# Causal scores, mask and weighing by halves of a 128-token chunk, with another order of the work

**Profiler page.** One profiled execution on the slowest core, in us unless ns is written; L12 is line 12 of the kernel. 1 busy time (PEld: TensorE's weight loads), 2 busy tenths in 40 slices (PEclk: granted clock), 3 DMA queues, 4 the chain that ended last, 5 costly groups with the idle time before them and its releaser, 6 DMA issues.

```text
span 41.6 us, 1217 instructions; the slowest of 8 cores (40.4 to 41.6 us)
## 1 busy us (share of the span) xinstructions
PE 36.7 (88%) x433; PEld 28.1 (68%) x433; DVE 26.6 (64%) x86; ACT 20.2 (49%) x56; POOL 19.1 (46%) x40
## 2 busy tenths in 40 slices
PE   1999999999999999999799999999999897976400
PEld 1241798778899544689588989898989674853200
DVE  0000606128998899889969999492747499877600
ACT  0009444532760079999999430647262656171300
POOL 4820050985199999999369200005050634034000
PEclk9999999999999999999999999999999999999995
DMA  0279689989500000000000000000000000003021
GB/s 0 12 172 321 77 240 263 278 252 329 217 16 0 0 0 0 0 0 16 0 8 8 0 0 16 0 0 0 16 0 0 0 0 0 8 10 116 0 82 44
DMA packets 2310, 2.60 MB, mean 62 GB/s; under 512 B 384, under 2 KB 1792, under 8 KB 2304
## 3 DMA queue, kind: packets, MB, share of 16 engines
q1 hardware_dynamic: 1584, 1.72, 16.8%
q10 hardware_dynamic: 720, 0.80, 6.8%
HBM read 2.26 MB, written 0.26 MB: 61 GB/s over the span
## 4 chain that ended last, share of the span: by engine, by line
PE 84%; DVE 4%; issue 3%; ACT 2%; DVEq 0%
PE bank L835 10%; PE bank L700 10%; PE bank L790 8%; PE bank L841 6%; PE bank L855 6%; PE bank L782 5%; PE bank L737 5%; PE bank L745 5%; PE bank L753 4%; PE bank L762 3%; PE bank L796 3%; PE bank L866 2%; PE bank L822 2%; ACT y_t L376 2%; PE bank L705 2%
## 5 line engine op out<-in xcount | busy, mean ns | idle before, releaser
L257 POOL TENSOR_TENSOR sgr<-sg,rstd 128x256 f32<-128x256 f32 x3 | 1.8, 616 | 7.9 <-DVE rstd L567 7.9
L547 DVE TENSOR_TENSOR probs<-bank,causal 128x512 f32<-128x512 f32 x8 | 5.0, 682 | 0.4 <-PE bank L782 0.4
L700 PE MATMUL bank<-const-bfloat16-1.0 128*128 128x512 bf16 x10 | 4.2, 576 | 0.8 <-PEq L1015 0.8
L835 PE MATMUL bank<-v_o,probs 128*64 128x33 f32 x128 | 4.5, 224 | 0.0
L835 PEld LDWEIGHTS bank<-v_o,probs 128*64 128x64 f32 x128 | 4.1, 138 | 0.3 <-issue 0.2
L790 PE MATMUL bank<-wvg,x1t_o 128*128 128x512 f32 x8 | 3.6, 592 | 0.0
L264 POOL TENSOR_TENSOR xb<-x,mu_b 128x128 f32<-128x128 f32 x4 | 1.8, 454 | 3.8 <-DVE x L589 3.8
L855 PE MATMUL bank<-wo_t,y_t 128*128 128x128 f32 x16 | 2.7, 288 | 0.6 <-ACT y_t L376 0.6
L198 POOL TENSOR_TENSOR xm_o<-x_o,bn_o 128x256 f32<-128x256 f32 x2 | 1.2, 615 | 4.3 <-DVE bn_o L457 4.3
L449 DVE TENSOR_SCALAR neg_im<-front_im_t 128x128 f32<-128x128 f32 x1 | 0.2, 227 | 4.3 <-DMA front_im_t<-front_im 4.3
L347 ACT ACTIVATE v_o<-bank,iv_o 128x256 f32<-128x256 f32 x4 | 1.7, 471 | 2.7 <-PE bank L790 2.7
(11 more groups left out here) (132 smaller groups left out, 95.0 us busy)
## 6 DMA issues: line engine op xcount, KB each, us to landing
tab_p<-keys_pre SPq DMA_DIRECT2D x1, 512.0 KB, 8.9
x_p<-x_pre SPq DMA_DIRECT2D x1, 256.0 KB, 6.4
wvg<-w_vg SPq DMA_DIRECT2D x1, 256.0 KB, 7.7
cos_sin<-turns ACTq DMA_DIRECT2D x1, 256.0 KB, 9.1
out<-res SPq DMA_DIRECT2D x4, 64.0 KB, 1.6
wqk<-w_qk ACTq DMA_DIRECT2D x1, 192.0 KB, 6.6
front_im_t<-front_im ACTq DMA_DIRECT2D x1, 128.5 KB, 3.5
front_re_t<-front_re SPq DMA_DIRECT2D x1, 128.0 KB, 3.3
```

The lines of the kernel that those rows point to most:

```text
L257: tt(sgr[:, t, :, :], sg[:, t, :, :], rstd[:, t, :].rearrange("p (h o) -> p h o", o=1).to_broadcast([128, HEADS, VAL]), ALU.mult).then_inc ...
L547: tt(probs[:, pair, r, :, :, :], ps_sc[pair][r].rearrange("p (t f i) -> p t f i", t=2, f=2), causal[:].rearrange("p (o u i) -> p o u i", o ...
L700: mm(ps[:], bright[:, 0:128], bright, start=True, stop=True)
L835: mm(ps_o[t][i:i + QUERIES, h * VA:(h + 1) * VA], probs[:, pair, r, n, f, i:i + QUERIES], v_o[:, t, h, :], start=(h == 0), stop=True, skip ...
```

**Starting point.**

| what | us |
|---|---|
| median of 3 runs | 43.17 (42.95 to 43.27) |
| the profiled execution's own time | 43.3 |
| its span, slowest core (first to last instruction) | 41.6 |
| all cores' spans | 40.4 to 41.6 |
| busy: TensorE matmuls / VectorE / ScalarE / GpSimd | 36.7 / 26.6 / 20.2 / 19.1 |
| share of TensorE in the chain that ended last | 84% |
| granted TensorE clock, share of full speed, 0 to 35 us / 35 to 41.6 us | 1.00 / 0.93 |
| steps of one chunk behind o: sum of squares, weights, root, inverse, copy of transposed y | 0.42, 0.17, 0.21, 0.20, 0.37 |

**Computes.**

```python
qr = q * cos + rotate_every_two(q) * sin          # 8 heads, keys of 16
kr = k * cos + rotate_every_two(k) * sin
qk = einsum('bhij'...) (qr, kr) * mask            # mask[i, j] = 0 where j > i, decay below
qk = qk / clip(abs(qk.sum(-1)), 1)
out = qk @ v                                      # values of 32
out = out * rsqrt(mean(out * out, -1) + eps)
out = (silu(x @ wg) * out) @ wo
```

**Modification.** Chunks are split into halves of 64 tokens. The block of late keys with early queries is all zero and is no longer computed. The block of early keys with late queries needs no mask: ScalarE copies it out of PSUM (`off`), and VectorE masks only the two blocks on the diagonal (`diag`), two banks in one instruction. In every odd chunk the two halves are swapped, in the tables, the input and the output, so that the strips of two chunks lie on different partitions. The weighing takes two 64x64 diagonal blocks per head, and the off-diagonal block behind the product with the state. o is multiplied by the gate on VectorE first and then by the head's scale on GpSimd, for all four chunks (before: the scale first, on GpSimd, for three of them, and both on VectorE for the last). All PSUM banks are one tensor and newly assigned, and the lists of all four compute engines have another order; the second call of `keep_warm`, two matmuls, is gone.

```diff
             def scores(pair):
@@
                 for n in range(2):
-                    cols = slice((2 * pair + n) * CHUNK, (2 * pair + n + 1) * CHUNK)
+                    first = (2 * pair + n) * CHUNK
+                    early, late = first + n * HALF, first + HALF - n * HALF
                     for f in range(2):
                         for r in range(4):
-                            rows = slice(32 * r, 32 * r + 32)
-                            last = mm(ps_sc[pair][r][:, (2 * n + f) * CHUNK:(2 * n + f + 1) * CHUNK],
-                                      k_t[rows, f, cols], qcs[rows, f, cols], start=True, stop=True)
+                            rows, bank = slice(32 * r, 32 * r + 32), ps_sc[pair][r]
+                            both = bank[rows_early[n], n * CHUNK + f * HALF:n * CHUNK + f * HALF + 2 * CHUNK].rearrange(
+                                "p (two c) -> p two c", two=2)[:, :, 0:HALF]
+                            mm(both, k_t[rows, f, early:early + HALF], qcs[rows, f, first:first + CHUNK], start=True,
+                               stop=True)
+                            last = mm(bank[rows_late[n], diag_col(n, f):diag_col(n, f) + HALF],
+                                      k_t[rows, f, late:late + HALF], qcs[rows, f, late:late + HALF],
+                                      start=True, stop=True)
@@
             def weigh(t):
-                pe.wait_ge(s_pr[pair], 4)
+                pe.wait_ge(s_pr[pair], 2)
                 pe.wait_ge(s_v, t + 1)
                 pe.wait_ge(s_vones, 1)
                 for h in range(HEADS):
                     f, r = divmod(h, QUAD)
-                    for i in range(0, CHUNK, QUERIES):
-                        mm(ps_o[t][i:i + QUERIES, h * VA:(h + 1) * VA], probs[:, pair, r, n, f, i:i + QUERIES],
-                           v_o[:, t, h, :], start=(h == 0), stop=True, skip_group_check=True)
+                    j, s, cols = r // 2, slot[pair][r], slice(h * VA, (h + 1) * VA)
+                    mm(ps_o[t][early, cols], diag[early, pair, j, s, n, f, :], v_o[early, t, h, :], start=(h == 0),
+                       stop=True, skip_group_check=True)
+                    last = mm(ps_o[t][late, cols], diag[late, pair, j, s, n, f, :], v_o[late, t, h, :], start=(h == 0),
+                              stop=True, skip_group_check=True)
+                last.then_inc(s_weighed, 1)
@@ across(t), behind the products with the state
+                pe.wait_ge(s_of[pair], 2)
+                pe.wait_ge(s_weighed, t + 1)
+                for h in range(HEADS):
+                    f, r = divmod(h, QUAD)
+                    last = mm(ps_o[t][late, h * VA:(h + 1) * VA], off[early, pair, r // 2, slot[pair][r], f, :],
+                              v_o[early, t, h, :], start=False, stop=True, skip_group_check=True)
@@ VectorE
-            def masked(pair, r):
-                tt(probs[:, pair, r, :, :, :], ps_sc[pair][r].rearrange("p (t f i) -> p t f i", t=2, f=2),
-                   causal[:].rearrange("p (o u i) -> p o u i", o=1, u=1).to_broadcast([128, 2, 2, CHUNK]), ALU.mult
-                   ).then_inc(s_pr[pair], 1)
+            def masked(pair, j):
+                tt(diag[:, pair, j, :, :, :, :].rearrange("p s n f i -> p s n (f i)"),
+                   two_banks(pair, j)[:, :, :, 0:CHUNK],
+                   causal[:].rearrange("p (s n f) i -> p s n (f i)", s=1, n=1).to_broadcast([128, 2, 2, CHUNK]),
+                   ALU.mult).then_inc(s_pr[pair], 1)
@@ ScalarE, four calls
+            def off_diagonal(pair, j):
+                act.wait_ge(s_pr[pair], j + 1)
+                copy(off[:, pair, j, :, :, :].rearrange("p s f i -> p s (f i)"), two_banks(pair, j)[:, :, 0, CHUNK:2 * CHUNK]
+                     ).then_inc(s_of[pair], 1)
@@ VectorE, then GpSimd
             def gated(t):
-                dve.wait_ge(s_sgr, t + 1)
-                tt(heads(y[:, t, :]), heads(ps_o[t][:, OUT])[:, :, 0:VAL], sgr[:, t, :, :], ALU.mult).then_inc(s_y, 1)
+                tt(og[:, t, :, :], heads(ps_o[t][:, OUT])[:, :, 0:VAL], sg[:, t, :, :], ALU.mult).then_inc(s_og, 1)
+            def gated_scaled(t):
+                pool.wait_ge(s_og, t + 1)
+                pool.wait_ge(s_rstd, t + 1)
+                tt(heads(y[:, t, :]), og[:, t, :, :],
+                   rstd[:, t, :].rearrange("p (h o) -> p h o", o=1).to_broadcast([128, HEADS, VAL]),
+                   ALU.mult).then_inc(s_y, 1)
@@ TensorE's list, first part: keep_warm gone, another order
             matrix_centered()
-            keep_warm(2, b[7])
@@ TensorE's list from the scores on
-            pe.wait_ge(s_tcp, 1)
-            pe.wait_ge(s_tsp, 1)
-            scores(0)
...
-            moments()
...
-            scores(1)
-            pe.wait_ge(s_pr[0], 2)
-            state_before()
-            weigh(0)
-            across(0)
-            state_on(0)
-            weigh(1)
-            state_on(1)
-            across(1)
-            state_on(2)
-            weigh(2)
-            across(2)
-            y_transposed(0)
-            weigh(3)
-            across(3)
-            out_projection(0)
+            scores(0)
+            pe.wait_ge(s_tcp, 1)
+            pe.wait_ge(s_tsp, 1)
+            pe.wait_ge(s_tcp, 2)
+            pe.wait_ge(s_tsp, 2)
+            scores(1)
+            pe.wait_ge(s_pr[0], 1)
+            pe.wait_ge(s_of[0], 1)
+            moments()
+            weigh(0)
+            pe.wait_ge(s_of[0], 2)
+            weigh(1)
+            state_before()
+            weigh(2)
+            state_on(0)
+            across(0)
+            state_on(1)
+            across(1)
+            across(2)
+            state_on(2)
+            weigh(3)
+            across(3)
+            y_transposed(0)
+            y_transposed(1)
+            out_projection(0)
+            y_transposed(2)
+            out_projection(1)
+            x2_transposed(0)
+            out_projection(2)
+            y_transposed(3)
```

More of the change, by code:

```diff
@@ L8 @@
 HEADS, KEY, VAL = 8, 16, 32
-CHUNK = 128
+CHUNK, HALF = 128, 64
 HALVES = CORES // BATCHES
@@ L85, in macaron_kernel @@
         sd3, rs3 = sb("sd3", [128, OWN]), sb("rs3", [128, OWN])
[L87 to L103, removed]
+        psum = ctx.enter_context(nc.psum_tensor("psum", [128, 8 * 512], fp32))
@@ new lines, in macaron_kernel @@
+        b = [psum[:, 512 * n:512 * n + 512] for n in range(8)]
+        ps_a, ps_b, ps_h, ps_m = b[0][:, 0:D], b[2][:, 0:D], b[3][:, 0:D + 1], b[5][:, 0:D + 1]
+        ps_g, ps_st = b[2][:, 0:D], b[5][:, 0:HEADS * VA]
+        ps_xto = [b[1][:, 0:256], b[4][:, 0:256]]
+        ps_zo = [b[6][:, 0:2 * (D + 1)], b[1][:, 0:2 * (D + 1)]]
+        ps_x1to = [b[2][:, 0:256], b[5][:, 0:256]]
+        ps_ko = [b[5][:, 0:256], b[3][:, 0:256]]
+        ps_xtp = [b[7][:, 0:256], b[0][:, 0:256]]
+        ps_zp = [b[3][:, 0:256], b[4][:, 0:256]]
@@ new lines, in macaron_kernel @@
+        ps_x1tp = [b[0][:, 0:256], b[2][:, 0:256]]
+        ps_kp = [b[6][:, 0:256], b[0][:, 0:256]]
+        ps_q = [b[7][:, 0:512], b[4][:, 0:512]]
+        ps_kt = [b[5][:, 0:512], b[1][:, 0:512]]
+        ps_sc = [[b[2][:], b[3][:], b[4][:], b[5][:]], [b[6][:], b[7][:], b[0][:], b[1][:]]]
+        ps_vg = [b[0][:], b[2][:], b[7][:], b[4][:]]
+        ps_o, ps_y = [b[3], b[4], b[2], b[6]], [b[7], b[0], b[1], b[5]]
+        rows_early, rows_late = [slice(0, HALF), slice(HALF, CHUNK)], [slice(HALF, CHUNK), slice(0, HALF)]
@@ L104, in macaron_kernel, with diag_col, two_banks @@
+        sc_bank = [[2, 3, 4, 5], [6, 7, 0, 1]]
+        slot = [[int(sc_bank[p][r] > sc_bank[p][r ^ 1]) for r in range(QUAD)] for p in range(2)]
+        def diag_col(n, f):
+            return 2 * CHUNK * n + f * HALF
+        def two_banks(pair, j):
+            lo, hi = sorted(sc_bank[pair][2 * j:2 * j + 2])
+            return psum[:].rearrange("p (s n c) -> p s n c", s=8, n=2)[:, lo:hi + 1:hi - lo, :, :]
         OUT, AFTER = slice(0, HEADS * VA), slice(HEADS * VA, HEADS * VA + D)
@@ L141, in macaron_kernel @@
         s_sc = [sem("scores0"), sem("scores1")]
-        s_pr = [sem("probs0"), sem("probs1")]
+        s_pr = [sem("diagonal0"), sem("diagonal1")]
+        s_of = [sem("off_diagonal0"), sem("off_diagonal1")]
+        s_weighed = sem("weighed")
         s_vg_ps, s_v, s_sg, s_st_ps, s_st, s_o = (
             sem(n) for n in ("vg_in_psum", "v", "silu", "state_in_psum", "state", "o"))
-        s_osq, s_den, s_ms, s_w8, s_root, s_rstd, s_sgr, s_og, s_y = (
-            sem(n) for n in ("o_squares", "den", "o_sums", "w8", "root", "rstd", "gate_scaled", "gated", "y"))
+        s_osq, s_den, s_ms, s_w8, s_root, s_rstd, s_og, s_y = (
+            sem(n) for n in ("o_squares", "den", "o_sums", "w8", "root", "rstd", "gated", "y"))
         s_yt_ps, s_yt, s_wo, s_x2, s_xb2, s_bn3, s_mv3, s_sd3, s_rs3, s_x2t_ps, s_x2t, s_f2, s_res = (
@@ L181, in constants_set @@
                                         ).then_inc(s_center, 1)
```

(127 more changed lines are left out.)

131 lines of the change are left out of this document (47 added, 84 removed).

**Predicted.** TensorE was taken to bound the stretch, with 84% of the chain of waits. Terms of −2.2 and +1.4 us summed to −0.8 us: predicted 42.3 us, range 40.9 to 43.9.

**Effect.** New time over old: 1.187, so slower.

| | before | changed |
|---|---|---|
| median, us | 43.22 (42.95 to 43.34, 4 runs) | 51.82 (51.22 to 52.79, 4 runs) |
| ratio to before | | 1.187, 95% interval 1.18 to 1.194 |
| spans of the eight cores in the profiled execution, us | 40.4 to 41.6 | 44.3 to 45.8, and one of 49.5 |

The change makes the kernel 8.6 us slower. Two things stand in the spans: seven cores are some 4 us longer (45.2 us in the mean, against 41.0 over all eight before), and one is another 4 us longer than those.

The account below looks back on a forecast made before the run.

Parts of the forecast that it names:

- the strongest case made against it: Neither scores nor weighing overlap, +2.0 and +1.0, and ScalarE's copies come late for the first weighing: 44.0 us.
- the price of three half matmuls for two whole ones: Weighing: 24 half-row matmuls per chunk for 16; free if overlapping, +0.5 per chunk if not; taken +0.25, four times: +1.0 us.
- The scores: Score matmuls: twice as many, in half-width weights, +0.2 us per pair of chunks, +0.4 us in all.
- Scores ahead of the earlier keys: Scores start before the earlier keys' products, so most of the 1.13 us between 19.55 and 20.68 goes: −0.9 us.
- the filling matmuls: The two filling matmuls at 7.94 us on the path go: −0.4 us.
- A late copy on ScalarE: ScalarE's four added copies of about 0.4 us count only if ScalarE ends a wait of the weighing.
- The tail: Last o to last output projection: about 3.2 us instead of 4.6, with projections 0 and 1 moved behind; counted −0.9 us.
- Off the path: VectorE's masks fall from 5.0 to about 2.8 us; counts only if VectorE ends a wait of the weighing.

**Why the prediction was wrong.**

Predicted were 42.3 us, within 40.9 to 43.9, and 51.8 were measured. The direction was wrong, and even the strongest case made against it, 44.0 us, fell 7.8 us short. (The terms add up to −0.8 us and so to 42.4 rather than 42.3; nothing hangs on it.)

**The main cause.** The block of early keys with late queries costs TensorE 32 matmuls of its own, of 64 rows and 64 columns each. On cores at full clock they take 4.2 us, one behind the other; and the weighing with 64 rows throughout lets the clock of some core fall to 1.2 GHz, which sets the time of the slowest core another 4 us higher. Without these 32 matmuls the changed kernel took 43.82 us against 44.32 of the kernel before on the same chip, which is no clear difference. With the same matmuls at full rows it took 47.72 us against 43.03, and that +4.7 us is the matmuls with the rest of the change; with the 64 rows of the change it took 51.68 us, which is +4.0 us for the clock. Together they are the 8.6 us.

**The step that failed first: the price of three half matmuls for two whole ones.** The prediction took +0.25 us per chunk, between nothing (they overlap) and +0.5 (half as many again), +1.0 in all. Measured was +1.05 per chunk, less 0.06 in two of the four, +4.1 in all. It was wrong to price a small matmul by the mean of the old ones, 66 ns. The prediction named the condition, that two matmuls on different rows and columns overlap, but did not look for the neighbour that each of these eight has. In the old weighing neighbours used different 64 columns and overlapped in pairs, so 66 ns was half of what one of them occupies its columns for. The eight of the off-diagonal block all use the same rows and the same columns and have nothing to overlap with: 131 ns each. Three runs show it: 8 such matmuls added to the kernel before took 1.05 us; with 128 rows each they took 1.05 us too; and when those of two chunks were taken in turn, on different columns, 16 took 1.05 us. The Trainium skill, "TensorEngine Tiling (Array Packing)", section "Key Properties", says that different tiles can load weights and multiply in parallel. The pair taken in turn agrees: 66 ns for 131. The same section says that a change of the tiling mode drains the engine; no run here isolates that.

**The diagonal blocks.** The prediction left open that halving the rows might pay. It hardly did: the diagonal blocks of two chunks took from 24.19 to 26.17 us, 0.99 us each, those of the other two 1.05 us, as before, and an instruction of 64 rows took 220 ns against 223 of 128 rows. Halving the rows saved next to nothing; fewer columns were not tried.

**The clock.** The prediction had no term for it, as the kernel before had 0.97 or more on all cores. In the changed kernel core 1 fell from 1.00 to 0.50 at 31 us, amid a stretch in which TensorE was busy throughout, and stayed there until beyond 44 us; its span was 49.5 us and that of the other cores about 45.2. Of eight executions of the changed kernel, seven had one to three cores with a mean clock of 0.85 to 0.89; only one such core was traced. With 128 rows in the same matmuls, in the same order and time, none of 32 cores in four executions was under 0.98. The Trainium skill, "TensorE: Matmul & The Clock Gate", Part 1, lays the gate to how busy the engine has lately been; the trace has it fall without idle time, so here busy time alone did not keep the clock, and using all rows did. On another chip, in the executions traced, it did not fall to half ahead of the last 2 us with eight half-row matmuls per chunk added between the full-row ones of the kernel before, nor in the changed kernel without its off-diagonal block; it did, for some 3 us, when the off-diagonal blocks of two chunks were taken in turn. This points to a long weighing with half rows throughout, but the changed kernel itself was not run on that chip, so it is not shown. Nor was it tried whether the extra rows help by their number, by the shape of the array that goes with them or by the values in them.

**The scores.** Twice the matmuls were to cost +0.4 us. From the first score to the end of the last there were about 2.26 us, against 1.17 + 1.10 before: nothing. Here the two matmuls of a head write different columns and the next head has other rows, so each has a neighbour to overlap with.

**Scores ahead of the earlier keys, −0.9 us; the filling matmuls, −0.4 us.** The scores no longer wait for VectorE's products of the earlier keys (19.91 to 20.66 us before), and the filling matmuls are gone, yet neither gave time. In the profiled executions the scores started at 20.4 us in the mean of the eight cores, against 20.0 before; the one core compared by its chain, 20.49 against 20.68, had a slow start before. The transposes of the own keys, ahead of the scores, now ended a wait for VectorE's rotation of the keys (18.98 to 19.79 us), and where the filling matmuls had been TensorE waited 0.37 us for ScalarE's centred matrix. So the step that failed was to count what leaves the chain as time gained: another wait, for VectorE and the own keys, stood right behind it, and the filling matmuls only filled one. Between the scores and the first weighing another 0.5 us was lost, once the products of the summed state, which moved behind it, are counted on both sides: a table load of 1.28 us on ScalarE and a copy of the off-diagonal block stood in the chain ahead of the moments. A late copy on ScalarE had been named as a danger.

**The tail, −0.9 us.** Measured −0.5 on the same core: from the last o to the end 8.77 us against 9.27. The mechanism came off in part. The y of the last chunk was ready 2.45 us behind its o instead of 3.53, but the last output projection started 4.28 us behind it instead of 4.58, where 3.2 had been forecast, as projections and transposes of the other chunks still stood ahead of it in TensorE's list. When the weighing is short, moreover, the scaling on GpSimd of 0.61 us per chunk becomes the wait: without the off-diagonal matmuls it stood in the chain from 31.61 to 32.83 us.

**Off the path.** The masks' fall from 5.0 to 2.6 us on VectorE was predicted as 2.8, and as worth nothing, which it was.

**What to carry to other kernels.**

Price a small matmul by what it shares with its neighbours and not by the mean of its group: a mean of 66 ns over matmuls that alternate between two halves of the columns means 131 ns for one alone, so a block split off to spare work should come interleaved with work on other columns. Cutting rows saved next to no time here and left half of the array's rows unused, and with that some core lost its full clock in seven of eight executions. In a program of eight cores look at the clock of each core, since the slowest alone is the time, and compare a stage over all cores: in the kernel before they differed by 1.1 us at the start of the scores.

**What the runs showed of the hardware that was not expected.**

- The granted clock fell to half in a stretch where TensorE was shown busy without a gap (7.77 us of 7.77 between 23.23 and 31.00 us on core 1). In seven of eight executions it hit one to three of eight cores that do the same work, and mostly others from one execution to the next. At half clock eight off-diagonal matmuls took 1.84 us instead of 1.05.
- Using 128 instead of 64 rows lengthened a weight load from 135 to 138 ns and a matmul instruction from 220 to 223 ns, and kept every core's mean clock at 0.98 or more: a kernel with more arithmetic took 47.72 us, the one with less 51.68.
- On the second chip four to six cores of each traced kernel had a granted clock of 0.81, a value between the two levels, for 6 to 15 us between 16 and 33 us. It came on two cores of a die while the other two stayed at 1.00, or on all four. The kernel before took 44.32 us there, against 43.2 and 43.0 on the two others; it has no trace on that chip, but its cores' mean clocks went down to 0.924. In the kernel before with eight matmuls more per chunk, the groups of core 2 were 12 to 14% longer than at full clock while this lasted, and not behind it:

```profile
23.96 1.20 PE bank L835 x22
...
25.91 1.18 PE bank L846 x16
...
32.94 1.05 PE bank L846 x16
```
